# Reordering the work around M, the first mixing and the last U, and building P and the first x' another way

## The edit

P is summed in two halves of four row blocks: for each of the halves 0 and 1 of the rows of P, blocks 0 to 3 first, evicted in f32, then blocks 4 to 7, which VectorE adds to the first sums while writing bf16. x of window 0 is loaded in f32 once; TensorE transposes it (32 transposes of 128x128 f32), ScalarE and VectorE evict x', and ScalarE casts x for G, so the loads of xT[0] and of the second copy of x[0] go. ScalarE casts the first three slices of Wk. The load of x[1] is issued ahead of the first four transposes of q, the two ff weights that are read first come first, and Wv' waits for x[1]. From window 1 on q uses other PSUM banks in another order, so that U waits for the third q tile and no longer for the fourth. The additions of bo for windows 1 and 7 are placed elsewhere.

```diff
+WK_ACT = 3
+WA_ORDER = [(h, i) for k in range(2) for h in range(2) for i in range(4 * k, 4 * k + 4)]
-    def q_pair(t):
-        return [2, 4, 6, 2][t]
+    def q_pair(w, t):
+        return [2, 4, 6, 2][t] if w == 0 else [4, 6, 2, 4][t]
+    def x_pair(t):
+        return [4, 6, 0, 2][t]
...
         load_x(0)
+        load_x(1)
         transpose_q(0)
-        load_x(1)
...
         load_xt(1)
-        load_xn(0)
...
-        e.wait_ge(pmm, 16)
+        e.wait_ge(pmm, 32)
+        load_w(wk2, wkT_h, l_wkf)
         load_w(wr, wrT_h, l_wr)
-        load_w(wk2, wkT_h, l_wkf)
+        load_xq(1)
+        e.wait_ge(l_xw[1], 64)
         load_w(wv2, wvT_h, l_wv2)
-        load_xq(1)
...
+        def x_transpose(t):
+            e.wait_ge(pad, [14, 16, 10, 12][t])
+            e.wait_ge(l_x0[t], 16)
+            for i in range(8):
+                m = e.transpose(pair(x_pair(t))[:, i * 128:(i + 1) * 128],
+                                x_f[t][:, i * 128:(i + 1) * 128], id_f[:])
+            m.then_inc(ftm, 1)
...
+            for n, (h, i) in enumerate(WA_ORDER[:12]):
+                e.wait_ge(cwa, n + 1)
...
+            e.wait_ge(cwa, 16)
+            for b in range(8):
+                e.wait_ge(pad, b + 1)
+                for i in range(4, 8):
+                    one(1, i, b)
...
             elif j < 2:
-                e.wait_ge(qex, NT * w + 4)
+                e.wait_ge(qex, NT * w + 3)
...
         for j in range(8):
             u_tile(1, j)
-            if j < 5:
-                h_transpose(0, 3 + j)
+            if 1 <= j < 6:
+                h_transpose(0, 2 + j)
...
-        for t in range(3):
-            q_exp(1, t)
+        q_exp(1, 0)
+        q_exp(1, 1)
         h_evict(0, 0)
+        q_exp(1, 2)
         h_evict(0, 1)
         q_exp(1, 3)
...
+        def p_add(q):
+            e.wait_ge(pmm, 16 + q + 1)
+            e.tensor_tensor(p_sb[:, q * 512:(q + 1) * 512], bank(q % 8), p_f[q][:],
+                            ALU.add).then_inc(pad, 1)
...
             if 2 <= c < 6:
                 add_bo(0, c - 2)
-            if c >= 4:
-                add_bo(1, c - 4)
+            if c >= 5:
+                add_bo(1, c - 5)
...
         for j in range(8):
             u_tile(0, j)
+            if j == 1:
+                add_bo(1, 3)
         moments1(0)
         q_max(1, 0)
         h_apply(0)
         q_max(1, 1)
         q_max(1, 2)
         mix(0, 0)
+        q_max(1, 3)
         mix(0, 1)
-        q_max(1, 3)
         q_sums(1)
-        mix(0, 2)
         for j in range(8):
             u_tile(1, j)
-            if j < 5:
-                mix(0, 3 + j)
+            if 1 <= j < 7:
+                mix(0, 1 + j)
...
             if w == NW - 2:
-                for t in range(NT):
-                    add_bo(w + 1, t)
...
                 z_stats(w, t)
+                if w == NW - 3:
+                    add_bo(NW - 1, t)
```

More of the change, by code:

```diff
@@ L77, in build_nc @@
     kn = [bf(f"kn{i}", 184 + i, T) for i in range(16)]
-    xt_f = [f32(f"xt_f{i}", 4 * i, 2 * T) for i in range(4)]
+    x_f = [f32(f"x_f{t}", 4 * t, D) for t in range(NT)]
     wa_f = [[f32(f"wa_f{h}{i}", 48 + 16 * h + 2 * i, 512) for i in range(8)] for h in range(2)]
     wk_f = [f32(f"wk_f{c}", 48 + 4 * c, D) for c in range(8)]
+    p_f = [f32(f"p_f{q}", 176 + 2 * q if q < 12 else 136 + 2 * (q - 12), 512) for q in range(16)]
     wo_f = [f32(f"wo_f{i}", 96 + 4 * i, D) for i in range(8)]
@@ L153, in build_nc @@
     l_wa = [[sem(f"l_wa{h}{i}") for i in range(8)] for h in range(2)]
-    l_first = [sem(f"l_first{i}") for i in range(4)]
+    l_x0 = [sem(f"l_x0{t}") for t in range(NT)]
     l_wk = [sem(f"l_wkc{i}") for i in range(8)]
@@ L175, in build_nc @@
     cwa = sem("cwa")
-    cxt = sem("cxt")
+    ftm = sem("ftm")
+    fta = sem("fta"); ftv = sem("ftv")
+    cxn = sem("cxn")
     cwk = sem("cwk")
@@ L179, in build_nc @@
     pea = sem("pea"); pev = sem("pev")
+    pad = sem("pad")
+    cwka = sem("cwka")
     gsa = sem("gsa"); gsv = sem("gsv")
@@ L224, in store @@
                             in_=xw[w % 3][:, t * D:(t + 1) * D]).then_inc(sto[w % 3], 16)
[L226 to L236, removed]
+        for h, i in WA_ORDER:
+            e.dma_start(out=wa_f[h][i][:], in_=wavT_h[:, (8 * h + i) * 512:(8 * h + i + 1) * 512]
+                        ).then_inc(l_wa[h][i], 16)
+            if h == 0:
+                e.dma_start(out=wo_f[i][:], in_=wo_h[:, i * D:(i + 1) * D]).then_inc(l_wo[i], 16)
+        for t in range(NT):
+            e.dma_start(out=x_f[t][:], in_=x_h[0, t]).then_inc(l_x0[t], 16)
         for c in range(8):
             if c % 4 == 0:
-                e.wait_ge(cwa, 8 * (c // 4 + 1))
+                e.wait_ge(cwa, 12 if c == 0 else 16)
             e.dma_start(out=wk_f[c][:], in_=wk_h[:, c * D:(c + 1) * D]).then_inc(l_wk[c], 16)
@@ L387, in tensor_program @@
     def tensor_program(e):
+        def x_transpose(t):
+            if t == 0:
+                e.wait_ge(ini, 5)
+            e.wait_ge(pad, [14, 16, 10, 12][t])
[4 more added lines that the diff above has]
+            m.then_inc(ftm, 1)
         def k_step(s):
@@ L390, in k_step @@
             if w == 0:
-                e.wait_ge(cwk, c + 1)
+                if c < WK_ACT:
+                    e.wait_ge(cwka, c + 1)
+                else:
+                    e.wait_ge(cwk, c - WK_ACT + 1)
             elif c == 0:
@@ L394, in k_step @@
             if s == 0:
[L395 to L402, removed]
+                e.wait_ge(fta, 2)
+                e.wait_ge(ftv, 2)
+            if s >= 4:
                 e.wait_ge(kex, s - 3)
             for i in range(8):
-                if s == 0 and i % 2 == 0:
-                    e.wait_ge(cxt, i // 2 + 1)
                 m = e.matmul(bank(s % 4), wk[:, c * D + 128 * i:c * D + 128 * (i + 1)],
@@ L412, in g_step @@
             w, c = s // 8, s % 8
-            if c == 0:
-                e.wait_ge(l_xn[w % 2], 32 * (w // 2 + 1))
+            if s == 0:
+                e.wait_ge(cxn, NT)
+            elif c == 0:
+                e.wait_ge(l_xn[w % 2], 32 * (w // 2 + w % 2))
             e.wait_ge(ktr[s % 8], 16 * (s // 8 + 1))
[L416 to L419, removed]
+            if s >= 2:
                 e.wait_ge(gac, 2 * (s - 1))
@@ L428, in p_product, with one @@
         def p_product():
[L430 to L446, removed]
+            def one(h, i, b):
+                col = (8 * h + i) * 512 + 128 * (b // 2)
+                m = e.matmul(bank(b), wavT[:, col:col + 128],
+                             wo[:, i * D + 512 * (b % 2):i * D + 512 * (b % 2 + 1)],
+                             start=(i % 4 == 0), stop=(i % 4 == 3))
+                if i % 4 == 3:
+                    m.then_inc(pmm, 1)
+            for n, (h, i) in enumerate(WA_ORDER[:12]):
+                e.wait_ge(cwa, n + 1)
+                if h == 0:
+                    e.wait_ge(cwo, i + 1)
+                for b in range(8):
+                    if n in (4, 8):
+                        if b % 2 == 0:
+                            e.wait_ge(pea, n - 4 + b // 2 + 1)
+                        else:
+                            e.wait_ge(pev, n - 4 + b // 2 + 1)
+                    one(h, i, b)
+            e.wait_ge(cwa, 16)
+            for b in range(8):
+                e.wait_ge(pad, b + 1)
+                for i in range(4, 8):
+                    one(1, i, b)
         def g_transpose(c):
@@ L489, in q_tile @@
                     e.wait_ge(kex, NS)
[L490 to L494, removed]
                 elif w == 1:
@@ L499, in q_tile @@
                     e.wait_ge(thv, 8 * (w - 1))
-            elif t == 2:
+            elif t == 1:
                 if w == 0:
-                    e.wait_ge(gac, 2 * NS)
+                    e.wait_ge(gac, 2 * NS - 2)
                 elif w == 1:
@@ L506, in q_tile @@
                     e.wait_ge(zt, 8 * (w - 1))
+            elif t == 2:
+                if w == 0:
+                    e.wait_ge(gac, 2 * NS)
+                else:
+                    e.wait_ge(uev, 8 * w)
             else:
@@ L510, in q_tile @@
                 for h in range(2):
-                    m = e.matmul(bank(q_pair(t) + h), xq[:, i * T + 128 * t:i * T + 128 * (t + 1)],
+                    m = e.matmul(bank(q_pair(w, t) + h), xq[:, i * T + 128 * t:i * T + 128 * (t + 1)],
                                  wq[:, i * D + 512 * h:i * D + 512 * (h + 1)],
@@ L559, in kf_window @@
                 elif m < 4:
-                    e.wait_ge(qex, NT * min(w + 1, NW - 1) + 3)
+                    e.wait_ge(qex, NT * min(w + 1, NW - 1) + 2)
                     if w == NW - 1:
@@ L601, in tensor_program @@
         p_product()
+        for t in range(NT):
+            x_transpose(t)
         for s in range(NS + LAG):
@@ L664, in p_evict, with wk_cast, x_evict, x_cast @@
             e.wait_ge(pmm, q + 1)
[L665 to L671, removed]
+            e.activation(p_f[q][:], bank(q % 8), ACT.Copy, bias=0.0, scale=1.0).then_inc(pea, 1)
```

(57 more changed lines are left out.)

## The computation

```
q = softmax(x Wq, over features);  k = softmax(x Wk, over tokens);  v = x Wv
y = q (k^T v / 8) / 1024 Wo + bo;  h = layernorm(x + y)
xr = mur*h + (1-mur)*h_prev;  xk = muk*h + (1-muk)*h_prev      (h_prev: one token earlier)
out = layernorm(h + sigmoid(xr Wr) * (relu(xk Wk)^2 Wv'))
x: 8 x 4096 x 1024 f32, all weights 1024 x 1024
```

## Baseline

| what | value |
|---|---|
| time, median of 3 runs | 927.03 us (926.25 to 927.34) |
| the profiled execution: its time, its span | 927.69 us, 926.2 us |
| spans of the 8 cores | 917.8 to 926.2 us |
| TensorE busy | 873.6 us, 94% of the span |
| VectorE busy | 613.9 us, 66% |
| ScalarE busy | 347.5 us, 38% |
| share of TensorE in the chain that ended last | 80% |

### Its profile

One profiled execution on the slowest core, in us unless ns is written; L12 is line 12 of the kernel. 1 busy time (PEld: TensorE's weight loads), 2 busy tenths in 40 slices (PEclk: granted clock), 3 DMA queues, 4 the chain that ended last, 5 costly groups with the idle time before them and its releaser, 6 DMA issues.

```text
span 926.2 us, 13183 instructions; the slowest of 8 cores (917.8 to 926.2 us)
## 1 busy us (share of the span) xinstructions
PE 873.6 (94%) x4160; PEld 409.4 (44%) x4160; DVE 613.9 (66%) x1032; ACT 347.5 (38%) x772; POOL 57.5 (6%) x85
## 2 busy tenths in 40 slices
PE   5889999999999577999999999999999999989996
PEld 2334444444445233445445445445444444434442
DVE  1256676676783265677777767777777777776755
ACT  2533222222224103445516426335435444416442
POOL 0021110100200000000100100100000000010000
PEclk9999999999999889899999999999999999999999
DMA  9999999896799913200730540470280190012022
GB/s 268 321 173 153 185 158 132 117 128 86 97 174 209 224 60 58 35 1 1 158 115 1 88 185 1 66 207 1 43 232 1 24 222 29 12 35 91 1 92 91
DMA packets 117235, 98.91 MB, mean 107 GB/s; under 512 B 72880, under 2 KB 100528, under 8 KB 117168
## 3 DMA queue, kind: packets, MB, share of 16 engines
q1 hardware_dynamic: 85888, 65.56, 28.9%
q0 software_dynamic: 31280, 32.51, 25.3%
HBM read 97.00 MB, written 16.78 MB: 123 GB/s over the span
## 4 chain that ended last, share of the span: by engine, by line
PE 80%; SPq 7%; DMA 4%; DVE 4%; issue 2%; ACT 1%; POOL 1%; DVEq 0%; POOLq 0%; ACTq 0%
PE pd L566 12%; PE pd L423 12%; PE pd L532 12%; PE pd L511 10%; PE pd L407 10%; PE pd L596 10%; PE pd L585 10%; SPq L264 3%; PE pd L548 3%; DMA xt<-xT 2%; DMA wk_f<-wk 2%; SPq L228 1%; DVE xw L922 1%; DMA xw<-x 1%; SPq L235 1%
## 5 line engine op out<-in xcount | busy, mean ns | idle before, releaser
L532 PE MATMUL pd<-m_sb,qT 128*128 128x512 bf16 x512 | 117.0, 388 | 7.6 <-ACT qn L698 3.7
L407 PE MATMUL pd<-xt,wk_sb 128*128 128x512 bf16 x512 | 119.4, 379 | 3.4 <-DMA xt<-xT 3.0
L596 PE MATMUL pd<-wv_sb,ka 128*128 128x512 bf16 x512 | 121.0, 379 | 0.0
L585 PE MATMUL pd<-wr_sb,xr 128*128 128x512 bf16 x512 | 120.9, 379 | 0.0
L423 PE MATMUL pd<-xn,kn 128*128 128x512 bf16 x512 | 119.0, 379 | 0.2 <-DVE g_acc L838 0.2
L511 PE MATMUL pd<-wq_sb,xq 128*128 128x512 bf16 x512 | 112.3, 379 | 1.0 <-DVE xw L893 1.0
L566 PE MATMUL pd<-xk,wk_sb 128*128 128x512 bf16 x512 | 112.0, 379 | 0.0
L651 ACT ACTIVATE kx<-pd,nm 128x512 bf16<-128x512 f32 x64 | 44.0, 687 | 142.2 <-DVE nm L824 118.8
L747 ACT ACTIVATE th<-pd 128x512 f32<-128x512 f32 x64 | 38.4, 600 | 131.6 <-PE pd L585 131.6
L838 DVE SCALAR_TENSOR_TENSOR g_acc<-g_acc,al,pd 128x512 f32<-128x512 f32 x112 | 82.4, 747 | 4.0 <-issue 0.8
L532 PEld LDWEIGHTS pd<-m_sb,qT 128*128 128x128 bf16 x512 | 50.7, 100 | 70.4 <-issue 14.8
(11 more groups left out here) (78 smaller groups left out, 880.9 us busy)
## 6 DMA issues: line engine op xcount, KB each, us to landing
xw<-x SPq DMA_DIRECT2D x32, 512.0 KB, 6.6
out<-xw SPq DMA_DIRECT2D x31, 512.0 KB, 3.6
xn<-x POOLq DMA_DIRECT2D x16, 512.0 KB, 11.8
xq<-xT POOLq DMA_DIRECT2D x8, 1024.0 KB, 10.2
xt<-xT POOLq DMA_DIRECT2D x7, 1024.0 KB, 14.8
wa_f<-wavT SPq DMA_DIRECT2D x16, 256.0 KB, 14.4
wo_f<-wo SPq DMA_DIRECT2D x8, 512.0 KB, 10.9
wk_f<-wk SPq DMA_DIRECT2D x8, 512.0 KB, 15.0
```

What stands on the lines that cost most here:

```text
L407: m = e.matmul(bank(s % 4), wk[:, c * D + 128 * i:c * D + 128 * (i + 1)], xt[w % 2][:, i * T:(i + 1) * T], start=(i == 0), stop=(i == 7))
L532: m = e.matmul(bank(2 + h), qT[:, d * T + 128 * t:d * T + 128 * (t + 1)], m_sb[:, d * D + 512 * h:d * D + 512 * (h + 1)], start=(d == 0), ...
L585: m = e.matmul(bank(4 + j % 2), xr[w % 2][:, k * T + 128 * t:k * T + 128 * (t + 1)], wr[:, k * D + 512 * h:k * D + 512 * (h + 1)], start=( ...
L596: m = e.matmul(bank(6 + j % 2), ka[:, k * T + 128 * t:k * T + 128 * (t + 1)], wv2[:, k * D + 512 * h:k * D + 512 * (h + 1)], start=(k == 0 ...
```

## Forecast, written ahead of the run

The prediction took TensorE to bound the kernel, running without pause outside a few holes. Gains of 17 us in M, 7 in the first mixing, 3 at the last U and 1 at the start sum to 28 us: 899 us, range 891 to 908.

## Measured

Change in run time: -2.6%.

The changed kernel takes 901.64 us (median of 4 runs, 901.27 to 905.87) where the kernel before took 927.03 us beside it (median of 3, 926.25 to 927.34): 25.4 us less by the medians. The ratio is 0.9738, with a 95% interval of 0.9702 to 0.9775, which makes it 24.3 us; the run of 905.87 us weighs in it. In some executions of any of these kernels one die runs slower and the time rises above 950 us; these are left out throughout, one of four here of the kernel before, two of four in the experiment that moves the additions of bo out of M (which so has two runs and no interval) and two of ten in the one of the new start.

What follows compares the result with a forecast made beforehand.

Steps and rivals of the forecast that it cites:

- one cost: Before the first U: transposes of q get later, but U needs them one tile at a time; nothing subtracted.
- one term: Start of the kernel: earlier x' of window 1 against a later first k step, net gain 1 us.
- the hole in M: In M: TensorE's 15.2 us wait for gt goes, plus about 2 us of slow matmuls after it: 17 us.
- a side remark: At the load of x[1] for M: the change also holds Wv' back for it; no separate size given.
- The step that failed: Before the first U: later transposes of q do no harm, since U needs them tile by tile; no cost given.
- The first mixing: U needs only q's third exponential, ending a 3.7 us wait and slow start; with small waits around it, 7 us.
- about as much in the next: First mixing: after 1.7 us lost in U's first eight matmuls, about as much is lost in the next.
- The last U: TensorE idles 2.7 us there at a 0.96 clock; four additions of bo leave VectorE's path: 3 us.
- The start: TensorE idles 3.0 us for x' of window 1; one x load less lands it earlier; net gain 1 us.
- The forecast delay of the first k step: At the start: 32 transposes, evictions and 16 additions cost about 1.5 us more than P's earlier end gives.
- The way to a slower kernel: Later windows' second q tile opens 3 us holes and 2 us restarts in six windows: 930 us; slower, chance 0.03.
- The other half of that way: At U: late transposes of q hold it, part of the 930 us case; slower, chance 0.03.

Runs made afterwards that it cites:

- the new start: Kernel before with only P in two halves of row blocks, x' of window 0 by TensorE transposes, x cast by ScalarE, one x load less: 925.73 us, ratio 0.9978.
- the new banks and the new mixing alone: Kernel before with only q's banks from window 1 on and the order of the first mixing changed: 919.84 us, ratio 0.9917.

## Looking back

### Why the prediction was nearly right, and where it was off

The forecast was 899 us in a range of 891 to 908 us, made of four terms, 17 + 7 + 3 + 1 = 28 us. Measured were 901.64 us, 25.4 us less than before. The holes were the right ones; one cost was booked as nothing, and one term was too small. These two errors partly cancelled, so the total is closer than its parts: on the slowest cores the four terms measure 16.8, 7.2, 2.6 and 2.7 us, and the cost 3.1 us.

**The main cause of the gain** is the hole in M. TensorE waited 15.2 us there on the slowest core (8.8 to 16.9 us on the eight), for an eviction of gt (G transposed, the operand of M) that stood in VectorE's program behind an addition to x[1], and x[1] came from memory only at 323.4 us. That the addition makes the hole was shown without moving any load: with the four additions moved behind M in the kernel before, no core waited and the time was 911.44 and 910.14 us, some 16 us less. With the change, the stretch from the first product of G to the first U is 16.8 us shorter, against the 17 us of the forecast, which counted the wait and a restart at low clock. Both parts are in the trace of the kernel before, the restart as 1.7 us where 2 us were forecast: the 16 matmuls after the wait took 5.29 us, the 16 ahead of it 3.62 us.

```profile
309.56 3.62 PE L478 MATMUL pd<-p_sb,gt 128*128 128x512 bf16 x16
328.33 5.29 PE L478 MATMUL pd<-p_sb,gt 128*128 128x512 bf16 x16 [15.16 <-DVE gt L860]
```

**Why x[1] was late** was put down to its place behind the transposes, with the load of Wv' as a side remark. The runs show two causes that can stand in for each other. With only the place changed, in the kernel before, the time was 912.67 us and 1.4 to 3.6 us of the hole remained. With the old place kept in the changed kernel, where Wv' is still held back, it was 902.31 us, and four cores waited 0.5 to 4.1 us. In both, x[1] arrived at about 311 us on the slowest core. The addition one slice later helps in the second of them and in the whole change; it was not run by itself, so what it is worth stays open.

**The step that failed** was "the transposes of q get later, but U needs them one tile at a time", which booked nothing for it. On the slowest core the first U waited 2.4 us for a transpose and then ran its next matmuls at low clock, so that the stretch to the next q tile grew by 3.1 us, from 15.0 to 18.1 us. The 3.1 us are the wait of 2.4 us and 1.7 us of slow matmuls, less a wait of 1.0 us for an eviction of U that is gone. The seven other cores didn't wait for a transpose there, and their spans were 895.7 to 897.8 us against its 900.0 us. In the kernel before the transposes had left their queue at 312.5 us and U began at 334.6 us; now they leave it at 320.6 us and U begins at 315.1 us, as M has no hole. So the forecast missed that the gain in M uses up the slack of the transposes: with only the load of x[1] moved, in the kernel before, they took as long, but U began at 322.6 us and no core waited. The cause of their slowness is the load of Wv' beside the transposes: with Wv' held until the last of them had landed, the four took 22.4 to 26.1 us of their queue on the eight cores and not 33.8 to 38.9 us, and the wait in the first U was gone. The kernel then took 900.15 us, 1.5 us less with intervals that overlap, as 1.0 to 1.6 us of waiting came back in the next U on three cores. The Trainium skill, DMA: Bandwidth & Descriptors, section "Issuing engines are not separate DMA queues", says that DMAs started by different engines end up on the same 16 DMA engines and interleave. The traces agree: Wv' comes from GpSimd's queue and the transposes from SyncE's, and holding the one took over 7 us off the other on every core.

**The first mixing** was put at 7 us, from the 3.7 us wait of U for the fourth exponential and the slow matmuls after it. Its stretch got 7.2 us shorter, and that part of the change alone, in the kernel before, gave a ratio of 0.9917, or 7.7 us. What the forecast had too large was the second part of the slow matmuls, "about as much in the next" eight as the 1.7 us of the first: they took 2.67 us, 0.8 us over the full rate.

```profile
374.54 2.67 PE L532 MATMUL pd<-m_sb,qT 128*128 128x512 bf16 x8
```

The slow matmuls were the clock: eight took 3.57 us after the wait and 1.89 us once it was back at the full level, and the stretch from 370 to 380 us had a granted clock of 0.69. The Trainium skill, TensorE: Matmul & The Clock Gate, section "What's actually happening", knows two levels, 1.2 and 2.4 GHz, and an idle TensorE falls to the lower; the two durations of the same matmuls agree with that.

**The last U** was put at 3 us. From the first k tile of the feed-forward part to the end the kernel got 2.6 us shorter. At the last U itself it is more: the wait fell from 2.7 to 0.6 us, and the 48 matmuls behind it from 12.12 to 10.52 us, as no slow restart is left, which is 3.7 us. So some 1.1 us were lost elsewhere in that stretch, and where wasn't found. The placement of the additions for window 7 was not run alone; that it is what helped is argued from the wait of 2.7 us, which stayed with the new banks and the new mixing alone and with the new start alone.

**The start** was put at 1 us and was worth 2.7 us on the slowest core, and 2.0 us as a part alone (ratio 0.9978). The forecast delay of the first k step, 1.5 us, was close: it came 1.2 us later. What was too small was the gain against it. The forecast let x' of window 1 land somewhat earlier; it landed early enough that nothing of the 3.0 us wait was left, nor on any other core. A wait of 0.4 us for the cast of a slice of Wk went too, and with it the stretch from the first k step to the first product of G got 3.9 us shorter.

**The way to a slower kernel**, new waits of the second q tile in six windows, 930 us, didn't happen: the waits of TensorE list no such row. The gate products whose results that tile needs were done in time. The other half of that way, late transposes of q that hold U, did, on one core of eight.

### What to carry to other kernels

An engine that works in order waits at its first late operand, whoever stands behind. So look at what stands ahead of the eviction and not only at who evicts, and put work that nobody needs yet, here an addition of a bias, behind work that another engine waits for; this alone was worth some 16 us, without touching a load.

Before a fix is credited to one part of a change, take the parts out one at a time from both sides. Here the place in the queue and the held-back load each removed most of the same hole, and a test from one side alone would have named a single cause where there are two.

When all cores must finish, price a wait by its worst core: a wait of 2.4 us that seven of eight cores never showed made the eighth the slowest, by 2.2 us in the profiled execution.

### What was not expected of the hardware

The issue of a DMA transpose held SyncE's queue for long while the DMA engines were loaded: 3.7 to 12.1 us each for the first four transposes of q in the kernel before, 6.7 to 12.8 us after on the slowest core, against a median of 1.2 us over all 32. What stands behind a transpose in that program waits that long before it is even issued.

A load's time to land depended much on its company. With Wv' and the transposes under way beside it, x[1] was issued by 283.5 us and landed at 311.6 us, some 28 us later. In the changed kernel, beside the transposes but without Wv', it was issued by 281.6 us and had landed by 300.4 us, some 19 us later, when the wait for it ended and Wv' was issued. Behind the transposes and without Wv' it was issued from 300.3 us on and landed at 311.3 us, 11 us later.
